# Turning closed count strips to source order once, on ScalarE, instead of in every node layer

## The chip, the cores and the metric

The kernel runs on one core of a Trainium2 chip. The metric is the device time of one execution in microseconds (us). A profile is one execution recorded by the hardware; its span runs from the first to the last instruction.

## The reference, cut to what matters

A graph of 2500 nodes (256 features) and 40000 edges, sorted by destination, passes through four blocks, each added to `x`: a relational graph layer pair with 8 edge types, a mixture of 8 experts, a graph network of three layers and a projection, and a second mixture of experts. The graph network is what the change is about:

```python
deg = segment_sum(ones, dst) + 1.0
norm = rsqrt(deg)[src] * rsqrt(deg)[dst]
h = h_in @ W
agg = segment_sum(h[src] * norm[:, None], dst)
return agg + h / deg[:, None] + b        # three times, with relu, then @ Wp + bp
```

The kernel doesn't gather rows for these three layers. It counts once how many edges lead from each source node to each destination node, and multiplies this 2500 x 2500 table of counts (padded to 2560) with the rows.

## The kernel before, in words

**Relational layers** (`relational_layer`, L1059 to L1590). There are two, and each walks 313 tiles of 128 edges. POOL gathers the source rows of a tile with one indirect DMA (L1189), into a ring of 32 tiles; it waits for TensorE (`summed`) every four tiles. ScalarE makes the one-hot matrices of four tiles at a time (`onehots`, L1306: four activations of L1313 and one of L1317), five groups ahead. TensorE sums the rows of each tile by relation and destination (L1510), DVE adds these to a window of sums (L1378), and TensorE multiplies a closed bucket of 128 destinations with the weights (L1542).

The same loop also makes the counts. For each edge tile TensorE multiplies two one-hot matrices in f16 (L1560), DVE adds the product to a *strip* (L1454): 128 source places on the partitions' axis, and for 128 destinations of a bucket the 20 tiles of sources, so a strip holds 2560 f16 counts per partition. As it is built, the tile of the source runs fastest: `strip[p, d * 20 + g]` counts edges from node `g * 128 + p` to destination `d`. The first layer closes strips 0 to 11, the second strips 12 to 19. Three strips are in work at a time (`COUNTS = 3`). When strip `b` closes, DVE merges its overhang into the next (`merge_strip`, L1456). Then

- SP stores it to `tab_counts` (`store_strip`, L1233 to L1236) and later clears its cells by a DMA (`clear_strip`, L1238 to L1248);
- TensorE sums it to the node degrees with 20 matmuls against a column of ones, each with a strided slice `cells[:, g, :]` as its stationary operand (`degrees`, L1563 to L1568), and ScalarE reads the result (`take`, L1325 to L1330).

The order of the work is written out by hand in steps `t`: each engine runs through `for t in range(steps)` (331 steps; 313 have an edge tile), and helper functions say what is due in a step. `strip_at(t, after)` (L1130) gives the strip that closed `after` steps ago. The store is due 1 step after closing (L1278), the degrees 4 steps after (`misc_at`, L1164), the clear 9 steps after (L1281). The misc products (`self`, `turned`, `gate`, `degree`) share one PSUM bank and one counter, in the order of `misc_at`. ScalarE and DVE also split the expert weights into two parts in the same loop (`high_piece`, L1319, and `low_piece`, L1461), a piece every 7 steps, which SP loads and stores.

**Node layers** (`node_layer`, L1786 to L2031). There are three, each over 20 tiles `b` of 128 destinations. SP loads a strip (`load_strip`, L847, three buffers). ScalarE and DVE copy it from f16 to fp32r into one of two `blocks` buffers, and turn it on the way to source order, the destinations of one source tile side by side:

```python
to = self.blocks[b % 2][:, OURS:NPAD].rearrange("p (g d) -> p g d", d=P)
v.tensor_copy(to, strip.rearrange("p (d g) -> p g d", g=TILES)[:, OURS // P:TILES, :])
```

So both read with a step of 20 elements, 40 bytes. ScalarE takes source tiles 0 to 6 (`block_first`, L1872 to L1877; `OURS = 7 * P`), DVE tiles 7 to 19 (`block_last`, L1920 to L1925). TensorE sums 21 products per tile (`dense`, L1985 to L1999): the node's own row (L1990) and 20 source tiles (L1996), 512 columns wide in layers 0 and 1 (two halves of 256) and 256 in layer 2. Then the row goes through

- ScalarE `low_half` (L1883) and DVE `whole_row` (L1931): scale and add the halves;
- TensorE `turn` (L2006): transpose;
- DVE bias and relu (L1940), ScalarE `turned_high` (L1890), DVE L1943: split into two parts;
- TensorE `multiply` (L2015): the next layer's weights;
- ScalarE `next_high` (L1894) and DVE `next_low` (L1955, in layer 2 L1949 and L1951).

TensorE's order in a tile is: source tiles 0 to 6 of tile `b`, `turn(b - 1)`, source tiles 7 to 19, `multiply(b - 1)` (L2019 to L2028). DVE's order is `whole_row(b)`, `next_low(b - 1)`, `block_last(b + 2)`, `turned_low(b)` (L1940 and L1943), in layers 0 and 1 then a weight piece (L1823). ScalarE's is `low_half(b)`, `next_high(b - 1)`, `block_first(b + 2)`, `turned_high(b)`, a weight piece (L1818). A copy for tile `b + 2` waits until the matmuls of tile `b` have read its buffer (`dense_full`).

Of the kernel before, what the change touches and what calls it, by code (L numbers as in the profile page):

```python
# [8 lines left out]
F16 = mybir.dt.float16  # L9
# [8 lines left out]
P = 128  # L18
# [3 lines left out]
TILES = -(-NODES // P)  # L22
# [73 lines left out]
TAKEN = 9  # L96
SPARE = 18
HOTS = 8
READ = 4
OURS = 7 * P  # L100
SPACING = 7
# [57 lines left out]
class Program:  # L159
# [899 lines left out]
    def relational_layer(self, layer):  # L1059
# [13 lines left out]
        counts = self.counts.bitcast(F16)  # L1073
        places = self.places.bitcast(F16)
        pair_hots = [self.scratch[:, k * PAIRS // 2:(k + 1) * PAIRS // 2].bitcast(F16) for k in range(PAIRHOTS)]
# [83 lines left out]
        def misc_at(t):  # L1159

            then = [("self", tile_at(closed, t))]
            if not first:
                then += [("turned", tile_at(left_at, t - 10)), ("gate", tile_at(left_at, t - 13))]
            b = strip_at(t, 4)  # L1164
            return [(what, b) for what, b in (*then, ("degree", b if b in strips_here else None)) if b is not None]
# [4 lines left out]
        with self.stage_block() as (block, sem):  # L1170
            hot_ready, squared, summed, added, merged, out_full, out_taken, h_done, h_stored = sem(
                "hot_ready", "squared", "summed", "added", "merged", "out_full", "out_taken", "h_done", "h_stored")
            half_used = sem("half_used")
            misc_full, misc_out, places_ready, src_hot, pair_hot, count_full, count_added, strip_merged = sem(
                "misc_full", "misc_out", "places_ready", "src_hot", "pair_hot", "count_full", "count_added", "strip_merged")
            piece_high_done, piece_low_done, fetched, kept, link = sem("piece_high_done", "piece_low_done", "fetched", "kept", "link")
# [23 lines left out]
            def _(sp):  # L1200
# [32 lines left out]
                def store_strip(b):  # L1233
                    n = b - strips_here[0]
                    strip_done(sp, b)
                    sp.dma_start(self.tab_counts[b], strip_cells(b, 0, P)).then_inc(strip_stored[n % 2], 16)  # L1236

                def clear_strip(b):  # L1238

                    sp.wait_ge(strip_merged, nth_strip(b) + 1 if b in strips_closed else len(strips_closed))  # L1240
                    if b in strips_here:
                        n = b - strips_here[0]
                        sp.wait_ge(strip_stored[n % 2], 16 * (n // 2 + 1))
                        sp.wait_ge(misc_full, nth["degree", b] + 1)
                    begin = b % COUNTS * COUNTROW // 2
                    to = self.counts[:, begin:begin + COUNTROW // 2].rearrange("p (a c) -> p a c", c=ZEROS)
                    of = self.zero.rearrange("p (a c) -> p a c", a=1).broadcast_to([P, CLEARS, ZEROS])
                    sp.dma_start(to, of).then_inc(counts_cleared[b % COUNTS], 16)  # L1248
# [10 lines left out]
                for t in range(steps):  # L1259
# [16 lines left out]
                    if n is not None and n + 2 < pieces:  # L1276
                        load_piece(n + 2)
                    b = strip_at(t, 1)  # L1278
                    if b in strips_here:
                        store_strip(b)  # L1280
                    b = strip_at(t, 9)  # L1281
                    if b in strips_cleared:
# [22 lines left out]
            def _(act):  # L1305
# [19 lines left out]
                def take(what, b):  # L1325
# [4 lines left out]
                    nc.scalar.activation(to, of, ACT.Copy).then_inc(misc_out, 1)  # L1330

                def relu(b):
                    act.wait_ge(out_taken, b + 1)
# [8 lines left out]
                for t in range(steps):  # L1342
# [3 lines left out]
                    if b is not None:  # L1346
                        relu(b) if first else row_root(b)
                    for what, b in misc_at(t):
                        take(what, b)
# [150 lines left out]
            def _(pe):  # L1500
# [62 lines left out]
                def degrees(b):  # L1563
                    strip_done(pe, b)
                    cells = strip_cells(b, 0, P).rearrange("p (d g) -> p g d", g=TILES)
                    for g in range(TILES):
# [219 lines left out]
    def node_layer(self, layer):  # L1786
# [9 lines left out]
        groups = self.project_groups() if final else self.node_groups(layer + 1)  # L1796
        psD, psT, psM = self.ps[0:2], self.ps[2:4], self.ps[4:6]
        begin, end = (2 if layer else 0), (TILES if final else TILES + 2)
        bias = [self.bias_turned[:, 2 * layer + k:2 * layer + k + 1] for k in range(chunks)]
        x3 = self.x[:, :].rearrange("p (t d) -> p t d", d=D)  # L1800
        with self.stage_block() as (block, sem):
# [69 lines left out]
            def _(act):  # L1871
                def block_first(b):  # L1872
                    strip = self.strip_of(act, layer, b)
                    if b >= 2:
                        act.wait_ge(dense_full, b - 1)
                    to = self.blocks[b % 2][:, 0:OURS].rearrange("p (g d) -> p g d", d=P)
                    nc.scalar.activation(to, strip.rearrange("p (d g) -> p g d", g=TILES)[:, 0:OURS // P, :], ACT.Copy).then_inc(blocks_first, 1)  # L1877

# [38 lines left out]
            def _(dve):  # L1917
                v = nc.vector

                def block_last(b):  # L1920
                    strip = self.strip_of(dve, layer, b)
                    if b >= 2:
                        dve.wait_ge(dense_full, b - 1)
                    to = self.blocks[b % 2][:, OURS:NPAD].rearrange("p (g d) -> p g d", d=P)
                    v.tensor_copy(to, strip.rearrange("p (d g) -> p g d", g=TILES)[:, OURS // P:TILES, :]).then_inc(blocks_last, 1)  # L1925

# [57 lines left out]
            def _(pe):  # L1984
# [34 lines left out]
                with self.when(pe, True):  # L2019
                    for b in range(TILES):  # L2020
                        dense(b, range(0, OURS // P))
                        if b:
                            turn(b - 1)
                        dense(b, range(OURS // P, TILES))
                        if b:
                            multiply(b - 1)
# [476 lines left out]
```

## Time and profile before

| | us |
|---|---|
| median of 3 runs | 2181.36 |
| lowest, highest | 2176.98, 2187.7 |
| the profiled execution | 2178.18 |
| its span | 2176.4 |
| relational layers 0 and 1, from the first edge sums to the last gate product | about 45 to 900 |
| node layers 0, 1 and 2 | about 1342 to 1746 |

In the rows of the next but one section, PE is TensorE's matmuls and PEld its weight loads, which overlap them; DVE is VectorE, ACT is ScalarE, POOL is GpSimd, SP is SyncE with its DMA queue SPq. A name such as `ps<-slots,rows` gives the output and the inputs of an operation. Idle time before an operation is shown with what ended it ("<-").

### The profile page before, as it was taken

Reading aid. Unit: us, or ns where it says so; the run is one execution under the profiler, and the core shown is the slowest. Engines: PE = TensorE matmul, PEld = TensorE weight load, DVE = VectorE, ACT = ScalarE, POOL = GpSimd, SP = SyncE. Lnnn points to the kernel's source line nnn. Section 1 sums busy time; section 2 is a strip of 40 time slices with the busy share of each in tenths; the row PEclk is TensorE's granted clock in tenths of the full one; section 3 lists DMA queues with packets and bytes.
Section 4 is the critical chain, followed back from the end, with each engine's and each line's share of the span. In section 5 each row is a group of like instructions: output and inputs, shape, how many; then the busy total and the mean of one; then the engine's idle time right before and its main releaser. Section 6 shows DMA issues by size and latency. Waiting matters only on the chain. (4 is left out here: it accounts for less than half of the span.)

```text
span 2176.4 us, 35354 instructions
## 1 busy us (share of the span) xinstructions
PE 1824.8 (84%) x10587; PEld 1572.8 (72%) x10587; DVE 1437.2 (66%) x3415; ACT 801.7 (37%) x1856; POOL 886.1 (41%) x860
## 2 busy tenths in 40 slices
PE   3899999968989999469999957997976645999997
PEld 3787777857878888458888846775766644888886
DVE  5677666626766666356666657886877855777774
ACT  4444343333444343003333325554544320333332
POOL 5777777737777777013343312000000001333332
PEclk9899999978999899769999978998998955999998
DMA  5899888867888888474624233664653276224262
GB/s 188 289 299 309 284 298 298 292 225 242 273 291 291 284 283 279 178 299 129 213 47 131 40 87 120 216 222 163 232 202 121 84 275 262 59 41 130 43 207 31
DMA packets 212735, 432.82 MB, mean 199 GB/s; under 512 B 25780, under 2 KB 123936, under 8 KB 208416
## 3 DMA queue, kind: packets, MB, share of 16 engines
q1 hardware_dynamic: 161848, 320.83, 40.8%
q0 software_dynamic: 48096, 106.74, 20.0%
q10 hardware_dynamic: 2568, 2.56, 0.4%
q8 instruction: 105, 1.72, 0.3%
q14 instruction: 118, 0.97, 0.1%
HBM read 256.77 MB, written 113.77 MB: 170 GB/s over the span
## 5 line engine op out<-in xcount | busy, mean ns | idle before, releaser
L1510 PEld LDWEIGHTS ps<-slots,rows 128*128 128x128 f32 x2504 | 372.4, 209 | 142.8 <-issue 63.7
L1510 PE MATMUL ps<-slots,rows 128*128 128x96 f32 x2504 | 399.1, 292 | 86.0 <-DMA rows<-tab_h,gidx_node 29.4
L1378 DVE TENSOR_TENSOR sums<-sums,ps 128x192 f32 x626 | 219.8, 351 | 254.4 <-PE ps L1510 228.4
L1542 PE MATMUL ps<-fixed,sums 128*128 128x256 f32 x1280 | 370.5, 413 | 2.3 <-DVE sums L1383 2.3
L1189 POOL DMA_INDIRECT rows<-tab_h,gidx_node x311 | 305.5, 982 | 100.4 <-issue 89.3
L1189 POOL DMA_INDIRECT rows<-tab_x,gidx_node x305 | 298.8, 980 | 95.7 <-issue 86.2
L2335 PE MATMUL ps<-ring,halves 128*128 x1128 | 289.6, 406 | 7.2 <-DVE halves L2402 3.6
L2366 PE MATMUL ps<-ring,halves 128*128 x752 | 282.6, 410 | 4.0 <-DVE halves L2407 4.0
L2451 ACT ACTIVATE x_all<-ps 128x512 f32<-128x512 f32 x188 | 113.2, 602 | 456.4 <-PE ps L2354 456.4
L1996 PE MATMUL ps<-node_rows,blocks 128*128 128x512 f32 (+1 forms) x1200 | 267.2, 376 | 0.8 <-ACT blocks L1877 0.8
L1542 PEld LDWEIGHTS ps<-fixed,sums 128*128 128x128 f32 x1280 | 235.8, 206 | 21.9 <-DVE sums L1383 2.6
L2335 PEld LDWEIGHTS ps<-ring,halves 128*128 128x128 f32 x1128 | 209.1, 192 | 50.5 <-issue 8.4
L1996 PEld LDWEIGHTS ps<-node_rows,blocks 128*128 128x128 f32 x1200 | 211.5, 204 | 32.0 <-ACT blocks L1877 1.3
L2096 POOL IOTA x_all<- 128x20 f32 x2 | 0.3, 148 | 494.9 <-POOLq L232 494.9
L2407 DVE TENSOR_TENSOR halves<-x_all,halves 128x512 fp32r<-128x512 f32 x188 | 130.1, 692 | 104.5 <-ACT halves L2452 104.5
L1313 ACT ACTIVATE slots<-iota,dst_in_bucket 128x96 f32<-128x96 f32 x626 | 181.1, 360 | 27.5 <-PEq L232 26.7
L2365 PE MATMUL ps<-ring,halves 128*128 x658 | 185.7, 282 | 0.0
L2366 PEld LDWEIGHTS ps<-ring,halves 128*128 128x128 f32 x752 | 142.4, 189 | 31.1 <-issue 4.4
L2312 POOL DMA_INDIRECT out<-x_all,place_of_slot x47 | 74.4, 1583 | 196.6 <-ACT x_all L2459 164.0
L2312 POOL DMA_INDIRECT x_sum<-x_all,place_of_slot x47 | 74.5, 1585 | 189.5 <-ACT x_all L2459 166.6
L2304 POOL DMA_INDIRECT x_all<-tab_node,token_of_slot x94 | 93.1, 991 | 122.0 <-POOLq L232 80.3
L2417 DVE TENSOR_TENSOR whole<-ps,acc 128x512 f32<-128x512 f32 x188 | 121.1, 686 | 31.8 <-PE ps L2335 24.6
(252 smaller groups left out, 2818.5 us busy)
## 6 DMA issues: line engine op xcount, KB each, us to landing
ring<-split_weights SPq DMA_DIRECT2D x16, 4096.0 KB, 14.8
split_weights<-fixed SPq DMA_DIRECT2D x176, 256.0 KB
sums<-fixed SPq DMA_DIRECT2D x80, 560.0 KB, 5.2
slots<-tab_counts SPq DMA_DIRECT2D x40, 640.0 KB, 4.1
fixed<-in_ffn_units SPq DMA_DIRECT2D x88, 256.0 KB, 3.9
split_weights<-weight_pieces SPq DMA_DIRECT2D x80, 256.0 KB, 2.5
fixed<-fixed SPq DMA_DIRECT2D x19, 700.0 KB, 5.8
tab_counts<-fixed SPq DMA_DIRECT2D x20, 640.0 KB, 5.0
```

Source lines behind the costliest of these rows:

```text
L1189: nc.gpsimd.indirect_dma_start(rows[:, s * D:(s + 1) * D], None, table, bass.IndirectOffsetOnAxis(ap=gidx[:, t:t + 1], axis=0)).then_inc(g ...
L1313: last = nc.scalar.activation(to[:, j * SLOTW:(j + 1) * SLOTW], self.iota[:, 0:SLOTW], ACT.Square, scale=-1.0, bias=self.rel[:, t:t + 1])
L1378: v.tensor_tensor(to, to, sums_bank(t).rearrange("p (s w) -> p s w", w=WIN), ALU.add).then_inc(added, 1)
L1510: last = t_.matmul(sums_bank(t)[:, k * SLOTW:(k + 1) * SLOTW], rows[:, s * D + k * P:s * D + (k + 1) * P], self.onehots[:, h * SLOTW:(h + ...
L1542: last = t_.matmul(to, lhs, weights[:, at:at + D], start=(n == 0), stop=(n == PRODUCTS - 1))
L1996: last = nc.tensor.matmul(to, self.blocks[b % 2][:, g * P:(g + 1) * P], self.node_tile(layer, g), start=False, stop=(g == TILES - 1))
L2312: nc.gpsimd.indirect_dma_start(to, bass.IndirectOffsetOnAxis(ap=self.place[:, i:i + 1], axis=0), yout[i % 2], None, compute_op=ALU.add).th ...
L2335: ins = nc.tensor.matmul(to, lhs[left], weights(slot, right, at, n), start=first and (left, right) == (0, 0), stop=last and left == 1)
L2365: nc.tensor.matmul(psY[i % 2][:, 0:D], hT_low[:, c * P:(c + 1) * P], weights(slot, 0, at, D), start=False, stop=False)
L2366: last = nc.tensor.matmul(psY[i % 2][:, 0:2 * D], hT_high[:, c * P:(c + 1) * P], both_halves(slot, at, D), start=(c == 0), stop=(c == HC - 1))
L2407: nc.vector.tensor_tensor(hT_low[:, b * 512:(b + 1) * 512], hT[:, b * 512:(b + 1) * 512], hT_high[:, b * 512:(b + 1) * 512], ALU.subtract) ...
L2417: last = nc.vector.tensor_tensor(h[:, b * 512:(b + 1) * 512], psH[b][:, :], bias(e, b * 512, 512), ALU.add)
```

## The change

In the relational layers ScalarE copies a closed strip into a new buffer in source order (`turn_strip`), in four parts of five source tiles (640 columns), in steps 2 to 5 after closing. The buffer `turned_strip` is the last 1280 columns of `scratch`, one for all strips, so the first part waits until the strip before it was stored and summed. The store reads that buffer in step 7, the degree products read it in step 8 (contiguous slices), and the clear comes in step 8 and waits for the four parts. The strips in `tab_counts` are thus in source order.

In the node layers ScalarE copies columns 0 to 1279 of a strip and DVE columns 1280 to 2559, both contiguous; TensorE turns the previous rows after source tile 9 instead of 6.

```diff
 SPARE = 18
+TURNS = 4
 HOTS = 8
 READ = 4
-OURS = 7 * P
 SPACING = 7
...
         counts = self.counts.bitcast(F16)
-        places = self.places.bitcast(F16)
+        places, turned_strip = self.places.bitcast(F16), self.scratch[:, SCRATCH - NPAD // 2:SCRATCH].bitcast(F16)
         pair_hots = [self.scratch[:, k * PAIRS // 2:(k + 1) * PAIRS // 2].bitcast(F16) for k in range(PAIRHOTS)]
...
                 then += [("turned", tile_at(left_at, t - 10)), ("gate", tile_at(left_at, t - 13))]
-            b = strip_at(t, 4)
+            b = strip_at(t, 8)
             return [(what, b) for what, b in (*then, ("degree", b if b in strips_here else None)) if b is not None]
...
             half_used = sem("half_used")
-            misc_full, misc_out, places_ready, src_hot, pair_hot, count_full, count_added, strip_merged = sem(
-                "misc_full", "misc_out", "places_ready", "src_hot", "pair_hot", "count_full", "count_added", "strip_merged")
+            misc_full, misc_out, places_ready, src_hot, pair_hot, count_full, count_added, strip_merged, strip_turned = sem(
+                "misc_full", "misc_out", "places_ready", "src_hot", "pair_hot", "count_full", "count_added", "strip_merged", "strip_turned")
             piece_high_done, piece_low_done, fetched, kept, link = sem("piece_high_done", "piece_low_done", "fetched", "kept", "link")
...
                     n = b - strips_here[0]
-                    strip_done(sp, b)
-                    sp.dma_start(self.tab_counts[b], strip_cells(b, 0, P)).then_inc(strip_stored[n % 2], 16)
+                    sp.wait_ge(strip_turned, TURNS * (n + 1))
+                    sp.dma_start(self.tab_counts[b], turned_strip).then_inc(strip_stored[n % 2], 16)
...
                     if b in strips_here:
-                        n = b - strips_here[0]
-                        sp.wait_ge(strip_stored[n % 2], 16 * (n // 2 + 1))
-                        sp.wait_ge(misc_full, nth["degree", b] + 1)
+                        sp.wait_ge(strip_turned, TURNS * (b - strips_here[0] + 1))
                     begin = b % COUNTS * COUNTROW // 2
...
                         load_piece(n + 2)
-                    b = strip_at(t, 1)
+                    b = strip_at(t, 7)
                     if b in strips_here:
                         store_strip(b)
-                    b = strip_at(t, 9)
+                    b = strip_at(t, 8)
                     if b in strips_cleared:
...
+                def turn_strip(b, k):
+                    n = b - strips_here[0]
+                    if k == 0:
+                        strip_done(act, b)
+                    if k == 0 and n:
+                        act.wait_ge(strip_stored[(n - 1) % 2], 16 * ((n - 1) // 2 + 1))
+                        act.wait_ge(misc_full, nth["degree", b - 1] + 1)
+                    cells = strip_cells(b, 0, P).rearrange("p (d g) -> p g d", g=TILES)
+                    to = turned_strip.rearrange("p (g d) -> p g d", g=TILES)
+                    part = slice(k * TILES // TURNS, (k + 1) * TILES // TURNS)
+                    nc.scalar.activation(to[:, part, :], cells[:, part, :], ACT.Copy).then_inc(strip_turned, 1)
+
                 def relu(b):
...
                         relu(b) if first else row_root(b)
+                    for k in range(TURNS):
+                        b = strip_at(t, 2 + k)
+                        if b in strips_here:
+                            turn_strip(b, k)
                     for what, b in misc_at(t):
...
                 def degrees(b):
-                    strip_done(pe, b)
-                    cells = strip_cells(b, 0, P).rearrange("p (d g) -> p g d", g=TILES)
+                    pe.wait_ge(strip_turned, TURNS * (b - strips_here[0] + 1))
+                    cells = turned_strip.rearrange("p (g d) -> p g d", g=TILES)
                     for g in range(TILES):
...
         psD, psT, psM = self.ps[0:2], self.ps[2:4], self.ps[4:6]
+        half = NPAD // 2
         begin, end = (2 if layer else 0), (TILES if final else TILES + 2)
...
                         act.wait_ge(dense_full, b - 1)
-                    to = self.blocks[b % 2][:, 0:OURS].rearrange("p (g d) -> p g d", d=P)
-                    nc.scalar.activation(to, strip.rearrange("p (d g) -> p g d", g=TILES)[:, 0:OURS // P, :], ACT.Copy).then_inc(blocks_first, 1)
+                    nc.scalar.activation(self.blocks[b % 2][:, 0:half], strip[:, 0:half], ACT.Copy).then_inc(blocks_first, 1)
...
                         dve.wait_ge(dense_full, b - 1)
-                    to = self.blocks[b % 2][:, OURS:NPAD].rearrange("p (g d) -> p g d", d=P)
-                    v.tensor_copy(to, strip.rearrange("p (d g) -> p g d", g=TILES)[:, OURS // P:TILES, :]).then_inc(blocks_last, 1)
+                    v.tensor_copy(self.blocks[b % 2][:, half:NPAD], strip[:, half:NPAD]).then_inc(blocks_last, 1)
...
                     for b in range(TILES):
-                        dense(b, range(0, OURS // P))
+                        dense(b, range(0, TILES // 2))
                         if b:
                             turn(b - 1)
-                        dense(b, range(OURS // P, TILES))
+                        dense(b, range(TILES // 2, TILES))
                         if b:
...
```

## Rows read from the trace of the kernel before

**Rows 1.** The page's part 1: busy us (share of the span) of each engine.

```profile
PE 1824.8 (84%) x10587; PEld 1572.8 (72%) x10587; DVE 1437.2 (66%) x3415; ACT 801.7 (37%) x1856; POOL 886.1 (41%) x860
```

**Rows 2.** Windows, layers 0 and 2: length, busy us per engine, PEclk, DMA, GB/s.

```profile
1401.80:1421.80 20.00, 18.13 (x89) 14.26 (x88) 17.05 (x22) 10.66 (x15) 0.00 (x0) 1.00 0.63 218
...
1661.80:1681.80 20.00, 13.22 (x85) 12.32 (x84) 16.38 (x24) 9.20 (x12) 0.00 (x0) 0.84 0.38 120
```

**Rows 3.** Order of time, layer 0: start us, length us, operation, idle before.

```profile
1403.20 0.98 PE L2015 MATMUL ps<-node_weights,turned 128*128 128x256 f32 x6 [0.62 <-DVE turned L1943]
...
1404.25 1.78 PE L1996 MATMUL ps<-node_rows,blocks 128*128 128x512 f32 x7
...
1405.13 3.27 DVE L1925 CAST blocks<-slots 128x1664 fp32r<-128x1664 f16 x1
...
1405.87 0.38 PE L2006 MATMUL ps<-ident,hn 128*128 128x128 f32 x2
...
1406.01 3.24 PE L1996 MATMUL ps<-node_rows,blocks 128*128 128x512 f32 x13
...
1408.30 0.60 DVE L1940 TENSOR_SCALAR hT<-ps,scratch 128x128 f32<-128x128 f32 x2
...
1409.87 0.78 PEld L2015 LDWEIGHTS ps<-node_weights,turned 128*128 128x128 f32 x6 [1.04 <-DVE turned L1943]
```

**Rows 4.** The order of time in layer 1.

```profile
1604.93 0.89 PE L2015 MATMUL ps<-node_weights,turned 128*128 128x128 f32 x6 [0.33 <-DVE turned L1943]
...
1607.69 3.24 PE L1996 MATMUL ps<-node_rows,blocks 128*128 128x512 f32 x13
...
1611.26 0.74 PEld L2015 LDWEIGHTS ps<-node_weights,turned 128*128 128x128 f32 x6 [0.75 <-DVE turned L1943]
```

**Rows 5.** The order of time in layer 2.

```profile
1725.98 0.41 PEld L2015 LDWEIGHTS ps<-node_weights,turned 128*128 128x128 f32 x3 [2.58 <-DVE turned L1943]
...
1727.44 3.17 DVE L1925 CAST blocks<-slots 128x1664 fp32r<-128x1664 f16 x1
...
1730.52 0.35 DVE L1940 TENSOR_SCALAR hT<-ps,scratch 128x128 f32<-128x128 f32 x1
...
1731.59 0.63 PE L2015 MATMUL ps<-node_weights,turned 128*128 128x256 f32 x3 [2.37 <-DVE turned L1943]
```

**Rows 6.** Groups by line, POOL, 60 to 420 us: busy, mean ns, idle.

```profile
L1189 POOL DMA_INDIRECT rows<-tab_x,gidx_node x281 | 274.5, 977 | 85.6 <-issue 79.5 <-PE ps L1510 6.1
```

**Rows 7.** The windows view, 60 to 420 us, columns as in rows 2.

```profile
60.00:420.00 360.00, 329.26 (x2180) 287.39 (x2179) 250.16 (x768) 145.71 (x430) 274.54 (x281) 0.93 0.89 295
```

**Rows 8.** Groups by line, shapes kept apart: operations that read contiguous columns.

```profile
L2407 DVE TENSOR_TENSOR halves<-x_all,halves 128x512 fp32r<-128x512 f32 x188 | 130.1, 692 | 104.5 <-ACT halves L2452 104.5
...
L2426 DVE TENSOR_TENSOR x_all<-ps,acc 128x256 f32<-128x256 f32 x94 | 39.9, 424 | 78.7 <-PE ps L2366 78.2 <-issue 0.5
...
L1818 ACT ACTIVATE weight_pieces<-weight_pieces 128x512 fp32r<-128x512 f32 x40 | 24.5, 614 | 0.0
...
L2400 DVE CAST halves<-x_all 128x256 fp32r<-128x256 f32 x47 | 14.2, 301 | 1.6
```

**Rows 9.** Groups by line, shapes kept apart: the copies of the strips.

```profile
L1925 DVE CAST blocks<-slots 128x1664 fp32r<-128x1664 f16 x40 | 129.2, 3233 | 4.9 <-PEq L232 4.9
...
L1877 ACT ACTIVATE blocks<-slots 128x896 fp32r<-128x896 f16 x40 | 75.1, 1879 | 2.8 <-PEq L232 2.8
```

**Rows 10.** The order of time at the end of layer 0.

```profile
1483.15 1.35 PEld L2015 LDWEIGHTS ps<-node_weights,turned 128*128 128x128 f32 x6 [5.10 <-DVE turned L1943]
```

**Rows 11.** Waits of PE, 60 to 480 us: total us, times, longest us.

```profile
PE ps L1510 <- ACT slots L1317: 14.0, 2, 12.9
```

**Rows 12.** The order of time in relational layer 0: a one-hot group, a sum.

```profile
319.42 0.52 ACT L1317 ACTIVATE slots<-slots 128x384 f32<-128x384 f32 x1
...
341.09 0.84 DVE L1378 TENSOR_TENSOR sums<-sums,ps 128x192 f32 x2 [0.25 <-issue]
```

**Rows 13.** The order of time: one set of degree products.

```profile
280.71 1.34 PEld L1567 LDWEIGHTS ps<-ones,fixed 128*128 128x128 f16 x20
```

## The prediction, made before the changed kernel was run

> **What bounds the kernel now.** I read first the page's busy shares [rows 1]: TensorE 84%, DVE 66%, ScalarE 37%, so no engine is full over the whole span and the stages must be read one by one. The chain that ended last lies in the expert stages, which this change doesn't touch. So I went on to the table of windows [rows 2] and the order of time in the two stages that it touches.
>
> In the node layers (1342 to 1746 us) TensorE is busy 18.1 of 20 us and DVE 17.1 (layer 0): which of them is waited for is seen in the order of time. One tile of layer 0 [rows 3]: DVE copies 3.27 us (L1925), then turns the rows before it (L1940, which begins as the copy ends), and the products of L2015 begin 1.57 us after that, 6.67 us after the last ones. TensorE waits for them, 0.62 us by its matmuls, 1.04 by its weight loads. So the cycle is DVE's, and TensorE has about a microsecond in hand. Layer 1 is alike, 6.33 us with a wait of 0.75 [rows 4]; layer 2 has matmuls of half the width, so TensorE waits 2.4 to 2.6 of 5.61 us [rows 5]. The pattern stands 19 times in layer 0, 19 in layer 1 and 17 in layer 2.
>
> In the relational layers (40 to 905 us) POOL starts 281 gathers in a window of 360 us, 0.977 us busy and 0.305 idle each, nearly all of that "issue" [rows 6]. That is 1.28 us per edge tile, one right after the other: POOL's issuing sets the pace. TensorE is close behind, 329 of 360 us busy, ScalarE is busy 146 [rows 7].
>
> **The change part by part.** The cost of a copy has two parts, and rows give both. A DVE operation at full rate takes 0.692 us for 512 columns and 0.424 for 256, so 1.05 ns a column and 0.156 us fixed; the cast from SBUF to SBUF takes 0.301 for 256, or 0.57 ns a column [rows 8]. The copy of L1925 reads with a stride of 40 bytes: (3.233 - 0.156)/1664 = 1.85 ns a column [rows 9].
>
> *DVE's copy becomes 1280 contiguous columns.* No row has a contiguous cast from f16 to fp32r. Bounds: 0.156 + 1280 x 0.57 = 0.89 us by the cast, 1.50 by the full-rate rows, 2.52 at today's strided rate; no cast has less than 0.57. I take 0.89, since L2400 is the nearest: a cast within SBUF into the same type. (By the Trainium skill, "VectorE: DVE Perf Modes", section "Mode 2×_2P", a single-source operation within SBUF makes two results a cycle even for 32-bit data. With its example's fixed cost that is, as an estimate, (640 + 150)/0.96 GHz = 0.82 us, and the sum would be some 1 us better. The rows of the casts agree with the factor of two.)
>
> *ScalarE's copy* goes from 896 strided columns (1.88 us) to 1280 contiguous ones, at most 0.614 x 1280/512 = 1.54 [rows 8, 9]. ScalarE is busy 10.7 of 20 us here [rows 2], so this is worth nothing by itself.
>
> *Layers 0 and 1.* DVE's cycle becomes 6.67 - 3.27 + 0.89 = 4.3 and 6.33 - 3.27 + 0.89 = 4.0 us. TensorE is late next. Its own work for a tile of layer 0 [rows 3]: 2.81 us from the first product to the first of the 13 tiles, and 13 at 0.23 (seven took 1.62 from start to the next start) are 2.99: 5.80 by matmul starts; by weight loads 6.67 - 1.04 = 5.63. I take the middle, 5.72. Layer 1: 2.76 + 2.99 = 5.75 or 6.33 - 0.75 = 5.58, so 5.67 [rows 4]. Gains: 19 x 0.95 = 18.1 and 19 x 0.66 = 12.5 us. The turning of the rows comes after ten tiles instead of seven, 0.69 us later; the 1.57 us from L1940 to L2015 still lie under the ten tiles left (2.3), with little over.
>
> *Layer 2.* DVE's cycle is the copy and 2.44 beside it [rows 5]: 1.46 from the products to the next copy, 1.07 from L1940 to the next products, less 0.09 of overlap. With 0.89 it is 3.33; TensorE's own work is 5.61 - 2.58 = 3.03 at the full clock. The granted clock was 0.84 in a window of layer 2, and 1.00 in one of layer 0, where TensorE waited less [rows 2]; I count on the full one. Gain 17 x (5.61 - 3.33) = 38.8. If four tiles stay at the half clock, where TensorE's 3.03 would be up to 6, up to 10 of that is lost.
>
> *Layer ends.* In layers 0 and 1 the last copy lies directly before the last L1940 while TensorE waits 5.10 us [rows 10]. It is 2.2 us shorter; the last weight piece may then have to wait until the one before it is stored, so I take 2 each, 4 together. The first copy of layer 0 gives some 0.5.
>
> *SP in the node layers* loads as many strips and pieces as before, in less time. ScalarE never waited for a piece (0.0 us before L1818) [rows 8]; if pieces came later than every 5.7 us, ScalarE would wait there and DVE behind it.
>
> *Relational layers: added work.* Four activations of 640 strided columns for each of 20 strips: 1.879 x 640/896 = 1.34 us [rows 9], with the fixed part about 1.4 each, 5.6 per strip, 112 us of ScalarE in all. Behind a part wait the one-hots, the weight piece, relu or root, and the misc reads of its step, and behind those TensorE and DVE. The one-hots are issued five groups ahead: the group finished at 319.94 was used by a sum at 341.09 [rows 12], 21 us later and the smallest lead I counted from the ninth group of layer 0 on. 5.6 us fit into that, and ScalarE's load goes from 40% to some 59% (146 + 12 x 5.6 of 360) [rows 7]. TensorE waited 14.0 us for one-hots, 12.9 of it once, at a layer's start [rows 11]. A piece can come up to some 5 us late to DVE, and TensorE behind it; but POOL runs up to 28 tiles ahead, so a stall of some microseconds is made up. New waits: the first part waits for DVE's merge (ScalarE used to wait two steps later for the degree product) and for the single turned buffer; the closest two strips, 18 and 19, close 12 steps (15 us) apart. Cost: 0, bounds -5 to +20.
>
> *Degree products* move from step 4 to step 8 after closing and load contiguous weights: 20 took 1.34 us [rows 13]. Even all of it, 27 us of TensorE, lies beside POOL's issuing: nothing. *SP's queue:* the store goes from step 1 to step 7 and waits for ScalarE; the clear goes from step 9 to 8 without its waits for the store and the degree. A late strip would hold SP's piece and sum transfers behind it, but SP stood at step 9 for the degree before, too. The bytes are the same.
>
> **Sum.** 18.1 + 12.5 + 38.8 + 4 + 0.5 = 74 us off the profiled 2178.2: 2104. The median of the runs is 3.2 above the profiled execution, so **2107 us**.
>
> **Rivals.**
> - *The copy runs at full rate only* (1.50 us). Layers 0 and 1 stay TensorE's (DVE 4.9 and 4.6), layer 2 takes 3.94 a tile: 17 x 1.67 = 28.4, the ends 3. Gain 62, time 2119. For it: f16 to fp32r has no row. Chance 0.14.
> - *The cast, not the stride, is the cost*, so the change doesn't do what it says: 2.52 us, tiles of 5.92, 5.67 and 4.96: 14.3 + 12.5 + 11.1 + 1 = 39, time 2142. Against it: ScalarE pays as much (1.879 us for 896, 0.614 for 512), and other casts don't. Chance 0.05.
> - *The relational layers give some back*: a late piece or misc read costs a microsecond for each of 20 strips, 20 us, time 2127. Chance 0.09.
> - *Slower: ScalarE's turning lies on the path of the one-hots.* The place is the group's last activation, for which TensorE waits; it decides once the lead falls from 21 us to under 5.6, for instance where the parts follow a long wait for a piece. Price 112 - 74 = 38, time 2219. For it: ScalarE stands in line behind others' waits; against: the leads. Chance 0.03. (The Trainium skill, "SBUF — State Buffer", section "SBUF: two separate sides", holds that each access that crosses to a new 16-byte line pays a penalty. The parts keep the 40-byte stride, so the rule speaks against giving them to an engine of the relational layers. The strided rows agree. Without the penalty the 80 parts would cost less than 62 us by the contiguous row, and this rival would not be slower.)
>
> **How the numbers follow.** The forecast has 0.65; the rest (0.04) is a gain beyond it. The range takes in the full-rate copy (2119), 20 us given back (2127) and, below, TensorE by its weight loads (4 us) and the runs' spread of some 10: 2093 to 2129. 0.5% is 11 us, about what a measurement of this kernel can tell: all rivals but the slow one are faster by more, and 0.02 is left for two of them together.
>
> **What would show it.** Right: the copy near 0.9 us, tiles of 5.7, 5.7 and 3.3, TensorE's wait for L1943 gone in layers 0 and 1, and 80 activations of about 1.4 us with the gathers still 1.28 apart. Wrong: relational layers that end over 10 us later, TensorE's waits for one-hots grown, or a copy above 1.5 us.

## The result, and the profile after

The changed kernel takes **2097.45 us** (median of 4 runs, 2096.2 to 2098.48), the kernel before 2181.3 (4 runs): a ratio of 0.9613, with a 95% interval of 0.9589 to 0.9637. The forecast was 2107, its range 2093 to 2129. The profiled execution took 2097.2 us, its span 2095.4. Run once more, later (`e12_changed_again`), it took 2100.62 (5 runs, 2096.28 to 2104.5; ratio 0.963, 0.9613 to 0.9648).

The page's part 1, which answers to [rows 1]: DVE is busy 138 us less, ScalarE 68 more.

```profile
PE 1785.4 (85%) x10587; PEld 1546.9 (74%) x10587; DVE 1299.0 (62%) x3415; ACT 869.6 (41%) x1936; POOL 885.6 (42%) x860
```

Groups by line with shapes kept apart, the copies [rows 9] and the new turning parts:

```profile
L1340 ACT ACTIVATE scratch<-fixed 128x640 f16<-128x640 f16 x80 | 103.7, 1341 | 53.9 <-DVE fixed L1473 49.3 <-DVE fixed L1468 2.4 <-issue 2.1
L1891 ACT ACTIVATE blocks<-slots 128x1280 fp32r<-128x1280 f16 x40 | 50.5, 1266 | 2.8 <-PEq L232 2.8
L1938 DVE CAST blocks<-slots 128x1280 fp32r<-128x1280 f16 x40 | 32.6, 818 | 4.9 <-PEq L232 4.9
```

DVE's copy went from 3.233 us to 0.818, and a turning part takes 1.34. (The estimate from the Trainium skill's page "VectorE: DVE Perf Modes", section "Mode 2×_2P", was 0.82: the trace's 0.818 agrees, also for a copy that makes 32-bit results from 16-bit ones.)

The order of time, one tile of layer 0 [rows 3]:

```profile
1402.59 0.38 PE L2019 MATMUL ps<-ident,hn 128*128 128x128 f32 x2
...
1402.73 2.56 PE L2009 MATMUL ps<-node_rows,blocks 128*128 128x512 f32 x10
1403.01 0.61 DVE L1953 TENSOR_SCALAR hT<-ps,scratch 128x128 f32<-128x128 f32 x2 [1.02 <-PE ps L2019]
...
1405.13 0.88 PE L2028 MATMUL ps<-node_weights,turned 128*128 128x256 f32 x6
...
1405.84 0.40 PE L2003 MATMUL ps<-node_rows,ident_high 128*128 128x512 f32 x1
...
1406.07 2.46 PE L2009 MATMUL ps<-node_rows,blocks 128*128 128x512 f32 x10
...
1406.95 0.82 DVE L1938 CAST blocks<-slots 128x1280 fp32r<-128x1280 f16 x1
```

TensorE has no idle time in brackets any more: its matmuls follow one another, and now DVE waits 1.02 us for it. Layer 1 is alike, with 1.34. One tile of layer 2 [rows 5]:

```profile
1627.62 0.41 PEld L2028 LDWEIGHTS ps<-node_weights,turned 128*128 128x128 f32 x3 [0.23 <-DVE turned L1956]
...
1629.09 0.82 DVE L1938 CAST blocks<-slots 128x1280 fp32r<-128x1280 f16 x1
...
1629.83 0.34 DVE L1953 TENSOR_SCALAR hT<-ps,scratch 128x128 f32<-128x128 f32 x1
...
1630.89 0.42 PEld L2028 LDWEIGHTS ps<-node_weights,turned 128*128 128x128 f32 x3 [0.25 <-DVE turned L1956]
```

Here TensorE still waits, 0.25 us instead of 2.58. The windows view, a stretch of the relational layers [rows 7] and one of layer 2 [rows 2]:

```profile
60.00:420.00 360.00, 320.47 (x2171) 279.03 (x2171) 249.03 (x765) 199.77 (x475) 275.12 (x279) 0.93 0.87 292
...
1606.00:1626.00 20.00, 19.79 (x155) 18.56 (x155) 14.78 (x38) 11.24 (x19) 0.00 (x0) 1.00 0.62 206
```

ScalarE is busy 54 us more in the first, POOL issues as before (279 gathers for 281). In the second the granted clock is 1.00, the 2.4 GHz level throughout, with TensorE busy 19.8 of 20 us; before it was 0.84, partly the 1.2 GHz level, with 13.2 busy.

**Where the 81.0 us between the spans came from**, by the first copy of layer 0 and the first and last products of L2015 (now L2028) of each layer in the order of time:

| us | before | after | gained |
|---|---|---|---|
| start to the first copy (relational layers and what follows) | 1341.90 | 1340.32 | 1.6 |
| first copy to first product | 14.63 | 12.79 | 1.8 |
| layer 0, first to last product | 126.62 | 108.15 | 18.5 |
| to the first product of layer 1 | 20.36 | 18.72 | 1.6 |
| layer 1 | 120.25 | 107.46 | 12.8 |
| to the first product of layer 2 | 16.79 | 13.96 | 2.8 |
| layer 2 | 103.96 | 61.42 | 42.5 |
| from there to the end | 431.89 | 432.58 | -0.7 |

The 1.6 us of the first row are no gain that can be told: in five profiled executions with these same relational layers (the changed kernel twice, and the runs e3, e4 and e5 below) the first copy comes at 1340.3 to 1343.5 us.

### The profile page after: what moved, and what is told of

Its sections match the earlier page's. It is cut to its first block and busy times, and to the rows that moved or that the text cites. A ratio compares the mean times of both kernels' runs of the same rounds, so it can differ in the third digit from the quotient of the medians.

```text
span 2095.4 us, 35452 instructions
## 1 busy us (share of the span) xinstructions
PE 1785.4 (85%) x10587; PEld 1546.9 (74%) x10587; DVE 1299.0 (62%) x3415; ACT 869.6 (41%) x1936; POOL 885.6 (42%) x860
## 3 DMA queue, kind: packets, MB, share of 16 engines
q1 hardware_dynamic: 161848, 320.83, 42.5%
## 5 line engine op out<-in xcount | busy, mean ns | idle before, releaser
L1524 PE MATMUL ps<-slots,rows 128*128 128x96 f32 x2504 | 398.4, 292 | 95.0 <-ACT slots L1315 32.3
L1556 PE MATMUL ps<-fixed,sums 128*128 128x256 f32 x1280 | 365.4, 408 | 1.8 <-DVE sums L1397 1.8
L2009 PE MATMUL ps<-node_rows,blocks 128*128 128x512 f32 (+1 forms) x1200 | 257.6, 365 | 0.2 <-ACT blocks L1891 0.2
L2009 PEld LDWEIGHTS ps<-node_rows,blocks 128*128 128x128 f32 x1200 | 201.8, 193 | 31.3 <-ACT blocks L1891 0.7
```

Source lines behind the costliest of these rows:

```text
L1524: last = t_.matmul(sums_bank(t)[:, k * SLOTW:(k + 1) * SLOTW], rows[:, s * D + k * P:s * D + (k + 1) * P], self.onehots[:, h * SLOTW:(h + ...
L1556: last = t_.matmul(to, lhs, weights[:, at:at + D], start=(n == 0), stop=(n == PRODUCTS - 1))
L2009: last = nc.tensor.matmul(to, self.blocks[b % 2][:, g * P:(g + 1) * P], self.node_tile(layer, g), start=False, stop=(g == TILES - 1))
```

## The experiments

Twelve runs. "Tile" is the steady distance from one tile's products to the next; "degrees" is TensorE's idle time before the degree products, "rows" its idle time for gathered rows, both from the waits of TensorE. The median of the kernel before lay at 2180.2 to 2181.6 on every chip used.

| run | median, us | ratio, 95% interval | first copy | degrees | rows |
|---|---|---|---|---|---|
| before | 2181.3 | | 1342 | 1 | 48 |
| changed | 2097.45 | 0.9589 to 0.9637 | 1340 | 12 | 57 |
| e12, changed again | 2100.62 | 0.9613 to 0.9648 | 1343 | 10 | 57 |
| e2, turned, node layers as before | 2176.47 | 0.9962 to 0.9991 | 1340 | 14 | 52 |
| e8, one part | 2099.28 | 0.9613 to 0.9661 | 1340 | 7 | 57 |
| e10, degrees at step 6 | 2115.4 | 0.9668 to 0.9706 | 1357 | 46 | 31 |
| e9, parts twice, degrees at step 12 | 2126.84 | 0.9731 to 0.977 | 1368 | 31 | 26 |
| e1, parts twice | 2183.77 | 1.0011 to 1.0042 | 1422 | 127 | 20 |
| e6, stride on the write | 2204.29 | 1.0091 to 1.014 | 1446 | 146 | 22 |
| e1, parts four times | 2402.98 | 1.1001 to 1.1039 | 1647 | 329 | 23 |
| e4, copy twice | 2118.2 | 0.9696 to 0.9728 | 1342 | | |
| e3, split 7 and 13 | 2104.5 | 0.9636 to 0.9671 | 1342 | | |
| e5, last layer 14 and 6 | 2095.76 | 0.9592 to 0.9629 | 1344 | | |
| e11, 14 and 6, degrees at step 12 | 2095.02 | 0.9589 to 0.9632 | 1342 | 0.5 | 60 |

**The relational part alone.**

```diff
-                    sp.wait_ge(strip_turned, TURNS * (n + 1))
-                    sp.dma_start(self.tab_counts[b], turned_strip).then_inc(strip_stored[n % 2], 16)
+                    strip_done(sp, b)
+                    sp.dma_start(self.tab_counts[b], strip_cells(b, 0, P)).then_inc(strip_stored[n % 2], 16)
```

The strided copies of before come back with it in the node layers.

> The relational part alone: ScalarE turns every strip as in the change and the degrees are summed from the turned buffer, but the store takes the strip as it was built, and the node layers copy with the stride as before (7 and 13 source tiles). My theory: the relational layers lie at the pace of POOL's issuing, the turning costs them nothing, and the whole gain is made in the node layers. Then this kernel takes what the kernel before takes, 2181 us, give or take 4, and layer 0 of the graph network begins its first copy within 3 us of 1342. Rival, the turning gives some back: 2190 to 2201 us, the first copy 10 to 20 us later. Rival, part of the gain came from the degrees' contiguous loads: 2170 to 2177 us.

Measured 2176.47, by the interval 0.1 to 0.4% under before. That is half a microsecond below what I gave, and inside the range of the rival with the degrees' contiguous loads. The first copy comes at 1340.2, about the lower end of the spread given above, and the tiles are those of before (6.67, 6.34 and 5.68 us). So the 104 us of ScalarE cost nothing as the change places them, and the gain is made in the node layers, but for some microseconds of the relational ones that this run can't rule out. Why the turning costs nothing is the next question.

**The parts doubled, and done four times.**

```diff
+                    for again in range(2 - 1):
+                        nc.scalar.activation(to[:, part, :], cells[:, part, :], ACT.Copy).then_inc(once, 1)
+                        act.wait_ge(once, (2 - 1) * (TURNS * n + k) + again + 1)
                     nc.scalar.activation(to[:, part, :], cells[:, part, :], ACT.Copy).then_inc(strip_turned, 1)
```

> The changed kernel with each of the 80 turning parts done twice, one after the other (80 x 1.34 = 107 us more of ScalarE). My theory: a strip's 10.8 us still fit into the lead of the one-hots (21 us at the least), and ScalarE's load in the window from 60 to 420 us goes from 200 to about 254 us of 360, so the time is that of the changed kernel, 2097 us, give or take 4. Rival, ScalarE's turning is on the path of the sums: up to 2204 us, and TensorE's idle time before sums that wait for one-hots grows by tens of us.

> The changed kernel with each of the 80 turning parts done four times (320 us more of ScalarE), to find where the cover ends. By the lead, a strip's 21.5 us are just what the smallest lead of the one-hots is, and ScalarE would be busy about 200 + 3 x 54 = 362 of the 360 us from 60 to 420. My theory: here the turning shows, 2105 to 2200 us, with idle time of TensorE before sums that wait for ScalarE. Rival, something hides ScalarE's work whatever its length (the gathers of POOL alone set the pace): 2097 us, give or take 4.

Measured 2183.77: 86 us more. My reason, the 21 us of lead of the one-hots, fell. (In the run with four times the parts, 4 stands for 2 in the edit; it took 2402.98, far above the 2200 that I gave as the most.) The node layers are as in the changed kernel (5.78, 5.76 and 3.27); the first copy comes 82 us later. The waits of TensorE in the doubled run, 40 to 900 us (total us, times, longest us), show the place:

```profile
PE ps L1585 <- ACT scratch L1344: 48.7, 8, 7.5
PE ps L1585 <- ACT fixed L1329: 45.9, 7, 8.3
PE ps L1528 <- ACT slots L1316: 29.5, 8, 12.9
PE ps L1528 <- DMA rows<-tab_h,gidx_node: 18.3, 13, 3.9
PE ps L1585 <- ACT hT L1329: 16.7, 2, 9.2
```

L1585 is the degree product (L1581 in the changed kernel). The wait for one-hots is what it was (29.5 us; 32.3 in the whole changed kernel); the wait before the degrees is new. L1344 is the second copy of a part. L1329 is ScalarE's read of an earlier product from PSUM, which stands behind the parts in its order: where the wait ended with one, the degree products began 0.1 to 0.6 us after the last part's end, and twice about 2. So the parts are behind these waits too. One strip in the order of time:

```profile
306.78 1.36 ACT L1342 ACTIVATE scratch<-fixed 128x640 f16<-128x640 f16 x1 [0.61 <-DVE fixed L1477]
...
316.00 1.33 ACT L1344 ACTIVATE scratch<-fixed 128x640 f16<-128x640 f16 x1
...
317.48 0.67 PE L1585 MATMUL ps<-ones,scratch 128*128 128x1 f16 x20 [5.09 <-ACT scratch L1344]
```

The parts begin as soon as DVE has merged the strip and end 10.6 us later; TensorE comes to step 8 at 312.4 and stands 5.09 us. The groups by line give the sum, of the changed kernel:

```profile
L1581 PE MATMUL ps<-ones,scratch 128*128 128x1 f16 x400 | 13.0, 164 | 11.6 <-ACT fixed L1328 5.6 <-ACT scratch L1340 3.8 <-ACT hT L1328 2.1
```

and of the doubled run:

```profile
L1585 PE MATMUL ps<-ones,scratch 128*128 128x1 f16 x400 | 13.6, 166 | 126.8 <-ACT scratch L1344 55.9 <-ACT fixed L1329 50.5 <-ACT hT L1329 16.7
```

A strip's turning of 10.7 us leaves a wait of 126.8/20 = 6.3, one of 21.3 us leaves 16.4. So in the mean over the strips 4.4 to 4.9 us are covered, in both runs; the change's 5.4 us stand right at that edge, and wait 0.6. (Strip by strip it varies: in the doubled run TensorE comes to the degree products 4.4 to 8.5 us after the first part begins, and in the changed kernel it waits there at 10 of 20 strips, 2.8 us at most.) Most of what is added beyond that is paid. Of the 115 us of new waiting, 37 are taken from the wait for gathered rows (57 to 20), and the rest, 78, is close to the 82 that the stage grew by; with four times the parts it is 317 less 34, so 283, beside 307; where the other 24 us lie is not shown.

**The degree products moved**, to test that place: four steps later with the doubled parts, two steps earlier with the parts as they are.

```diff
-            b = strip_at(t, 8)
+            b = strip_at(t, 12)
             return [(what, b) for what, b in (*then, ("degree", b if b in strips_here else None)) if b is not None]
```

> The changed kernel with each turning part done twice, as in the run that took 2184 us, but with the degree products 12 steps after a strip closes instead of 8. In that run TensorE stood 127 us before the degree products, waiting for the turned buffer (12 us in the changed kernel). My theory now: the place at which the turning is paid is this wait and no other; a strip's turning of 10.8 us stood against about 4.5 us of cover (10.8 less 127/20). Four steps more are 4 to 5 us of cover, so 1 to 2 us a strip are left, 20 to 40 us in all, which the waits for gathered rows take up for the most part (37 us of them went in that run): 2097 to 2115 us. Rival, the one-hots or the reads behind the parts on ScalarE would be late all the same: 2150 us and above.

> The changed kernel with the degree products 6 steps after a strip closes instead of 8, the turning done once. It asks how near the edge the change stands. My theory: the cover falls from about 4.8 us (5.4 less 12/20) by two steps of 1.0 to 1.28, to about 2.5, so TensorE stands about 2.9 us before each strip's degree products, 50 to 60 us in all instead of 12; the waits for gathered rows can take up some 37 of the 43 more: 2100 to 2115 us. Rival, the cover is the one-hots' lead of 21 us: 2097, no change, and the wait before the degree products stays at 12 us.

The doubled parts cost 26 to 29 us now instead of 86, so the wait at the degrees was most of the price. It was not all of it, and I had said 2115 at most. The waits of TensorE in that run, 40 to 930 us:

```profile
PE ps L1585 <- ACT fixed L1329: 17.2, 6, 5.0
PE ps L1578 <- DVE fixed L1472: 12.5, 13, 1.9
PE ps L1568 <- ACT hT L1329: 10.8, 4, 6.1
PE ps L1538 <- ACT degree L1329: 9.4, 5, 2.5
```

L1568 and L1538 are the gate product and the turning of rows. They wait for reads of PSUM that stand behind the parts on ScalarE, as the rival said; L1578, the count products, waits for DVE. The degree products (L1585) themselves still wait 31 us in all, the largest part for such a read. With the degrees at step 6 the single parts cost 15 to 18 us: TensorE's wait before them rises from 12 to 46 us, a little less than the 50 to 60 expected, and the median is 0.4 us above what I gave. So the change as it stands has about two steps between nothing and a loss of 15 us.

**One part instead of four** (`TURNS = 1`).

> The changed kernel with a strip turned by one activation of 2560 columns instead of four parts in four steps. 0.18 + 2560 x 1.81 ns = 4.8 us by the parts' row, 20 times. My theory: the lead of the one-hots (21 us) covers 4.8 us at once as well as four times 1.34 us in four steps, so 2097 us, give or take 4, and the four parts are worth nothing. Rival, what stands behind it on ScalarE in its step (the weight piece for DVE, the reads of PSUM that TensorE waits for) comes late: 1 us or more for each of 20 strips, 2117 us and above.

2099.28: no difference that can be told. The one activation takes 4.81 us, and in the changed kernel the four parts run back to back anyway, as the order of time shows there:

```profile
279.74 0.28 DVE L1473 TENSOR_TENSOR fixed<-fixed 128x240 f16<-128x240 f16 x1
...
280.06 5.04 ACT L1340 ACTIVATE scratch<-fixed 128x640 f16<-128x640 f16 x4 [2.29 <-DVE fixed L1473]
...
289.10 0.64 PE L1581 MATMUL ps<-ones,scratch 128*128 128x1 f16 x20
```

ScalarE runs ahead of TensorE's steps and waits for the merge, so four steps of its program spread little over time: from the first part's start to the last one's end a strip takes 5.0 to 7.2 us, where other work of ScalarE comes between them.

**The stride on the write.**

```diff
-                    cells = strip_cells(b, 0, P).rearrange("p (d g) -> p g d", g=TILES)
-                    to = turned_strip.rearrange("p (g d) -> p g d", g=TILES)
-                    part = slice(k * TILES // TURNS, (k + 1) * TILES // TURNS)
+                    cells = strip_cells(b, 0, P).rearrange("p (d g) -> p d g", g=TILES)
+                    to = turned_strip.rearrange("p (g d) -> p d g", g=TILES)
+                    part = slice(k * P // TURNS, (k + 1) * P // TURNS)
```

> The changed kernel with a turning part taken as a quarter of the destinations instead of a quarter of the source tiles: each part reads 640 counts in a row and writes them with a stride of 256 bytes (20 source tiles) instead of reading with one of 40 bytes and writing in a row. If the stride of reads alone costs, a part takes 0.18 + 640 x 0.85 ns = 0.72 us in place of 1.34, 80 parts 58 us instead of 104. If the stride of writes costs as much, 1.3 us or more. Either way my theory gives the time of the changed kernel, 2097 us, give or take 4, since ScalarE has the time to spare; the rival with ScalarE on the path would give some us less with the shorter parts.

2204.29. By the groups by line a part takes 3.19 us, more than twice the 1.34 of the strided read:

```profile
L1340 ACT ACTIVATE scratch<-fixed 128x640 f16<-128x640 f16 x80 | 236.1, 3193 | 51.8 <-DVE fixed L1473 49.6 <-DVE fixed L1468 2.2
```

It is neither the 0.72 us nor the price of the strided read, and the kernel's time, which I had given as unchanged in either case, came out wrong too. With some 12 us a strip it is another kernel beyond the cover: 146 us of waiting before the degrees, 107 us above the changed kernel.

**DVE's copy done twice in the node layers.**

```diff
+                    v.tensor_copy(self.blocks[b % 2][:, half:NPAD], strip[:, half:NPAD]).then_inc(once, 1)
+                    dve.wait_ge(once, b + 1 - begin)
                     v.tensor_copy(self.blocks[b % 2][:, half:NPAD], strip[:, half:NPAD]).then_inc(blocks_last, 1)
```

> The changed kernel with DVE's copy of 1280 columns done twice in the node layers, one after the other (about 0.85 us more of DVE for each tile). My theory: layers 0 and 1 are TensorE's, DVE waits about 1 us there for the turned rows, so their tiles stay at 5.8 us, give or take 0.1; layer 2 is still DVE's, so its tile goes from 3.27 to about 4.1, 17 x 0.85 = 14 us, and with 1 to 3 us at the start and the ends the kernel takes 2112 us, 2109 to 2118. Rival, DVE still sets the cycle of all three layers: 55 x 0.85 = 47 us more, 2144. Rival, TensorE sets that of all three: 2097 to 2100.

2118.2, which is 0.2 above what I gave. The tiles are 5.78 and 5.76 us in layers 0 and 1, unchanged to the last digit shown, and 4.12 in layer 2, where the order of time shows TensorE waiting for DVE again:

```profile
1631.06 0.42 PEld L2030 LDWEIGHTS ps<-node_weights,turned 128*128 128x128 f32 x3 [1.09 <-DVE turned L1958]
```

From the first copy to the last product it takes 340.2 us for 322.5: 14.5 of the 17.7 lie in layer 2, the rest at the ends of layers. So layers 0 and 1 are TensorE's, and a still shorter copy on DVE would bring nothing there.

**The split of the copy moved.**

```diff
-        half = NPAD // 2
+        split = 7
+        half = split * P
...
-                    elif b >= begin:
-                        pe.wait_ge(blocks_last, b + 1 - begin)
                     for g in tiles:
+                        if g == split and b >= begin:
+                            pe.wait_ge(blocks_last, b + 1 - begin)
```

and, for the other run, `split = 14 if final else TILES // 2`.

> The changed kernel with the old split of the contiguous copy: ScalarE 7 source tiles (896 columns), DVE 13 (1664), the turning of the rows still after ten. It tells whether the gain came from reading whole rows or from giving DVE less to copy. My theory, the reading: DVE's copy takes 0.156 + 1664 x 0.517 ns = 1.02 us, 0.20 more, which layers 0 and 1 hide and layer 2 pays: 17 x 0.20 = 3.4, so about 2101 us, 2098 to 2103. Rival, the smaller share matters in all layers: 55 x 0.2 = 11 us or more, 2108 and above.

> The changed kernel with 14 source tiles for ScalarE and 6 for DVE in the last layer alone (1792 and 768 columns), the turning of the rows still after ten tiles. DVE's copy takes 0.156 + 768 x 0.517 ns = 0.55 us, 0.27 less; ScalarE's goes from 1.27 to about 1.70 and still ends before the relu that it waits for. My theory, DVE still sets the cycle of layer 2 by the 0.25 us that TensorE waits in a tile: tiles of 3.0 to 3.05 us, 17 x 0.25 = 4 us less, 2093 us, 2092 to 2096. Rival, TensorE's own work is the 3.27: 2097, no change.

With DVE's old share, read in rows, the copy takes 1.02 us, layers 0 and 1 keep 5.78 and 5.76, layer 2 goes to 3.46: 3.2 us more in that layer. The median is 2104.5, 4 above the changed kernel's second median and 7 above its first: the layer's part is as expected, and the total over my bound by 1.5. So 77 us of the change's 81 to 84 (2181.4 less 2104.5) come from reading rows, whoever copies. (The later turning of the previous rows is part of this run and of all others with contiguous copies; what it brings by itself was not tried.) With 14 tiles for ScalarE, DVE's copy takes 0.555 us, but the tile of layer 2 goes only to 3.155, not 3.0 to 3.05. There TensorE has no wait left, by the order of time in layer 2:

```profile
1630.04 0.42 PEld L2029 LDWEIGHTS ps<-node_weights,turned 128*128 128x128 f32 x3
1630.04 0.62 PE L2029 MATMUL ps<-node_weights,turned 128*128 128x256 f32 x3
...
1630.39 0.19 PEld L2004 LDWEIGHTS ps<-node_rows,ident_high 128*128 128x128 f32 x1
```

Its own work is the 3.155. The layer is 2.0 us shorter (59.44 for 61.42); the median, 2095.76, can't be told from the changed kernel's.

**Both improvements together.** The edits are shown above.

> The changed kernel with the degree products 12 steps after a strip closes and with 14 source tiles for ScalarE in the last layer: what the runs so far point to as the better version. The 12 us that TensorE waits before the degree products go, but POOL's issuing may set the pace there: 0 to 5 us less. The last layer's tile of 3.155 us in place of 3.27 gives 2. So 2091 to 2096 us beside 2097 of the changed kernel; rival, no difference that can be told.

> The changed kernel itself on this chip, beside the run that is built on it: 2097 us, give or take 4. A shift would be that of the chip, and the other runs of this group are then read against it.

2095.02 beside 2100.62 on the same chip, with intervals that overlap. In the trace the wait before the degrees is gone (0.5 us), but the wait for gathered rows takes 3 us of it and the first copy comes 1 us earlier; the last layer gives its 2. It is the best version here by its median, and the one with room to spare at the degrees, but that it is faster isn't settled.

## Why the prediction was right, and where it wasn't

- **The copy**: 0.89 us taken, 0.818 measured. Right in kind, and a little below the lowest of the bounds: the nearest row's 0.57 ns a column was the best price that I allowed, and this copy pays 0.52. The full-rate and the cast rival are out: a copy of 1.50 or 2.52 us doesn't appear.
- **Layers 0 and 1**: TensorE became the bound, as predicted, with tiles of 5.78 and 5.76 for 5.72 and 5.67. 19 x 0.895 = 17.0 and 19 x 0.577 = 11.0 us instead of 18.1 and 12.5. The middle between matmul starts (5.80 and 5.75) and weight loads was not the value; the starts alone were.
- **Layer 2**: 17 x 2.41 = 41.0 us for 38.8; the tile is 3.27, not 3.33, and before's mean was 5.69, not the 5.61 of the one tile in [rows 5]. DVE is still the cycle, as said. TensorE's own work was put at 3.03 and is 3.155 by e5. The clock did rise to 1.00.
- **Layer ends and starts**: 4.5 us predicted, 11.1 measured (80.1 from the first copy to the last product, less the 69.0 above). This is the largest mis-sized term: I had counted the last copies of two layers and the first one. The table shows more of it: 1.5 and 1.8 us in the last steps of layers 0 and 1 (18.5 - 17.0, 12.8 - 11.0), 1.6 and 2.8 between layers, 1.8 at the start, 1.5 in the last tiles of layer 2.
- **Relational layers**: 0 taken, and measured within a few microseconds of it (-1.6 in the table, with e2 beside it). The number was right and the reason wrong. I took the cover from the one-hots' lead, 21 us, and added that a stall of microseconds is made up since POOL runs ahead. The runs show a cover of 4.4 to 4.9 us in the mean, from the merge to the degree product in TensorE's order, and that a third of the wait is made up (37 of 115 us). By my reason the doubled parts would have cost nothing either. That the single ones cost nothing was luck: their 5.4 us happen to be about as long as the cover. I had placed the degree products under "beside POOL's issuing: nothing" by their own time, and named SP's queue behind the new wait but not TensorE's degree products. The slower rival had the right engine and the wrong place and point: it decides at about 5 us a strip, not where a 21 us lead falls below 5.6. With parts of twice the length the gain was gone (2183.77), though not the 38 us beyond it of the rival's price.
- **The total**: 81.0 us between the spans for 73.9, which is the ends (6.6) and the stages before them (1.6), less 0.4 in the tiles and 0.7 lost after layer 2. The median of before lies 3.1 us above its profiled execution, that of after only 0.25, so the 3.2 us that I added account for the rest of the 9.6 between 2107 and 2097.45, but for rounding. (The chances that I gave add up to 1.02.)

## What to carry to other kernels

A layout that several stages read is best made once, in a stage where an engine is idle; the gain is then read off stage by stage, up to the engine that is late next. For the added work, the cover isn't the smallest lead of the engine's usual product but the shortest way from the work's own input to its own first reader, here from the merge to the degree product: look for the new wait in the queue of the bounding engine and count the time up to it. Double the added work once: a kernel that loses nothing by the work may lose all of its gain by twice as much.

## What the runs showed of the hardware

- ScalarE paid different prices for a strided read and a strided write, with steps of different length. With rows it takes 0.84 ns a column (0.943 us for 896, 1.266 for 1280), so 0.19 us fixed; read with a step of 40 bytes (1.341 - 0.19)/640 = 1.80 ns; written with a step of 256 bytes (3.193 - 0.19)/640 = 4.7 ns. The Trainium skill's page "SBUF — State Buffer", section "SBUF: two separate sides", names a penalty for accesses that cross to a new 16-byte line; the rows agree that strides cost, on the read as on the write, and put a price on each. Whether the write costs more by its side or by its longer step, no run here tells.
- DVE's contiguous copy from f16 to fp32r takes 0.555, 0.818 and 1.019 us for 768, 1280 and 1664 columns: 0.52 ns a column, where a strided one takes 1.85.
- The 20 degree products with contiguous weights take 0.66 us to load instead of 1.34 [rows 13], from 288.99 us in the changed kernel:

```profile
288.99 0.66 PEld L1581 LDWEIGHTS ps<-ones,scratch 128*128 128x128 f16 x20
```
